# First attention of a four-layer kernel: score matmuls on 32-row groups of the array, value sums of four heads packed into one set of PSUM rows

**Profiler page.** How to read it: one execution, slowest core, us unless ns; L and a number is a source line. 1 busy time by engine, 2 the same in 40 slices (tenths; PEclk the granted TensorE clock), 3 DMA queues, 4 the chain that set the end, 5 groups by cost and what they waited for, 6 DMA issues and landing times. The chain is left out here.

```text
span 3698.6 us, 74718 instructions
## 1 busy us (share of the span) xinstructions
PE 3026.3 (82%) x22307; PEld 2223.6 (60%) x22339; DVE 2118.0 (57%) x5013; ACT 1587.1 (43%) x3405; POOL 623.8 (17%) x609
## 2 busy tenths in 40 slices
PE   2999999999688477379986756968639999999999
PEld 0333333433476433156754545857529999999999
DVE  7888888887364378742155450164555555555554
ACT  1787877878422233132323323513333333333332
POOL 4011110100001166521031041075220000000000
PEclk9999999999899799669997577988869999999999
DMA  5123233131501100031113013431130000000000
GB/s 184 34 92 98 90 94 95 55 93 42 171 20 30 32 24 20 4 133 48 57 50 123 0 66 113 140 91 56 46 103 1 6 6 6 0 6 6 6 6 6
DMA packets 219439, 208.09 MB, mean 56 GB/s; under 512 B 43843, under 2 KB 199136, under 8 KB 219126
## 3 DMA queue, kind: packets, MB, share of 16 engines
q1 hardware_dynamic: 210038, 180.62, 15.9%
q0 software_dynamic: 9216, 25.12, 2.0%
HBM read 130.17 MB, written 79.04 MB: 57 GB/s over the span
## 5 line engine op out<-in xcount | busy, mean ns | idle before, releaser
L675 DVE TENSOR_REDUCE l0a_mx<-l0a_ps_a 128x4 f32<-128x1024 f32 x512 | 610.6, 1219 | 137.3 <-PE l0a_ps_a L537 118.5
L629 ACT ACTIVATE l0a_pr<-l0a_ps_e 128x512 f32<-128x512 f32 x1024 | 601.1, 597 | 132.4 <-PE l0a_ps_e L547 110.1
L547 PE MATMUL l0a_ps_e<-l0a_q,l0a_k 128*128 128x256 bf16 x2048 | 401.3, 280 | 33.1 <-issue 22.7
L3328 DVE SCALAR_TENSOR_TENSOR l3f_sg<-l3f_sg,l3f_wt,l3f_ps_u 128x96 f32<-128x96 f32 x1024 | 252.9, 308 | 303.9 <-ACT l3f_sg L920 303.9
L547 PEld LDWEIGHTS l0a_ps_e<-l0a_q,l0a_k 128*128 128x128 bf16 x2048 | 161.6, 99 | 357.6 <-ACT l0a_pr L629 202.7
L920 ACT ACTIVATE l3f_sg<-l3f_ps_g 128x384 f32<-128x384 f32 x256 | 125.9, 492 | 568.5 <-PE l3f_ps_u L833 568.1
L537 PE MATMUL l0a_ps_a<-l0a_k,l0a_q 128*128 128x512 bf16 x1024 | 323.8, 400 | 10.0 <-DVE l0a_mx L675 8.5
L561 PE MATMUL l0a_ps_o<-l0a_pr,l0a_v 128*5 128x256 f32 x4096 | 316.0, 382 | 2.4 <-ACT l0a_raw L635 0.7
L833 PE MATMUL l3f_ps_g<-l3e_gate,l3f_xt 128*128 128x384 f32 x1536 | 315.9, 340 | 0.0
L833 PE MATMUL l3f_ps_u<-l3e_up,l3f_xt 128*128 128x384 f32 x1536 | 309.4, 335 | 0.0
L833 PE MATMUL l3f_ps_y<-l3e_down,l3f_ht 128*128 128x256 f32 x1536 | 306.0, 295 | 1.2 <-DVEq L985 1.2
(11 more groups left out here) (535 smaller groups left out, 5279.9 us busy)
## 6 DMA issues: line engine op xcount, KB each, us to landing
l0a_q<-l0a_qs SPq DMA_DIRECT2D x128, 96.0 KB
l0a_k<-l0a_ks SPq DMA_DIRECT2D x128, 96.0 KB
slots_in<-zero SPq DMA_DIRECT2D x1, 10240.0 KB, 33.0
l2e_xi<-slots_in SPq DMA_DIRECT2D x80, 128.0 KB, 2.0
slots_out<-l2e_yo SPq DMA_DIRECT2D x80, 128.0 KB, 1.7
l3w_raw<-l_grouped SPq DMA_DIRECT2D x16, 384.0 KB, 3.8
wbuf<-in_L_ffn_W_dram SPq DMA_DIRECT2D x4, 1408.0 KB, 12.4
l0a_ks<-l0a_kp SPq DMA_DIRECT2D x6, 768.0 KB, 3.3
```

What stands on the lines that cost most here:

```text
L547: ins = nc.tensor.matmul(ps_e[g % 2][:, c, :], k_sb[s][:, g, i, c * P:(c + 1) * P], q_sb[s][:, i, :], start=True, stop=True)
L629: nc.scalar.activation(pr[(i % 2) * G + g][:], ps_e[g % 2][:], ACT.Exp).then_inc(e_done, 1)
L675: nc.vector.tensor_reduce(mx[:, :, 2 * gp:2 * gp + 2, i], ps_a[gp][:], AX.X, ALU.max).then_inc(a_free, 1)
L3328: c.step(nc.vector.scalar_tensor_tensor(h[:, cols], sg[:, cols], w.wt[u][:, k:k + 1], ps[:, cols], ALU.mult, ALU.mult))
```

**Starting point.**

| what | value |
|---|---|
| median of three runs | 3702.47 us |
| span of the profiled execution | 3698.6 us |
| first and last pass_e matmul | 103.4 and 943.6 us |
| stretch 100 to 700 us: VectorE busy | 498.8 us |
| the same stretch: L675 reductions, and tiles (16 reductions each) | 360, 22.5 |
| the same stretch: ScalarE waits for pass_e matmuls | 86.6 us |
| the same stretch: L675 waits for pass_a matmuls | 82.2 us |
| share of the granted TensorE clock, 100 to 200 us and 300 to 400 us | 1.00 and 0.95 |

**Computes.**

```python
def _L0_xattn_ref(qkv, y):            # qkv, y: (64, 64, 256)
    N_HEADS = 16
    bs, width, length = qkv.shape
    ch = width // N_HEADS             # 4
    q = qkv.reshape(bs * N_HEADS, ch, length)
    k = v = y.reshape(bs * N_HEADS, ch, -1)
    scale = 1.0 / math.sqrt(math.sqrt(ch))
    weight = jnp.einsum('bct,bcs->bts', q * scale, k * scale)
    weight = jax.nn.softmax(weight.astype(jnp.float32), axis=-1).astype(weight.dtype)
    a = jnp.einsum('bts,bcs->bct', weight, v)
    return a.reshape(bs, -1, length)
...
x = x + _L0_xattn_ref(_layernorm(x, axis=-1), ctx_2048)
```

**Patch.** The zero rows of the key stacks go: the four groups of keys share one 128-row tile, and every score matmul reads only the 24 or 26 rows of its own group. pass_a is cut into matmuls of 256 columns, and the queue alternates pass_e on group g with pass_a on group g ^ 1. The value weights are put into a band of 35 columns, 15 zeros, the 5 columns, 15 zeros; a slice of 20 columns of it puts head j of four into rows 5j to 5j+4 of the column group, so eight matmuls accumulate into one set of rows, and ScalarE copies the sums once per tile. The zeroing of the stacks is left out, and the value bands are zeroed instead. The product with the inverted sums and the addition to x move from VectorE to GpSimd, and VectorE runs one tile further ahead with its maxima. Numerators and denominators go through one buffer in DRAM, with 4 stores per tile instead of 8.

```diff
+    PACK = 4
+    CELL = CH + 1
+    LEAD = (PACK - 1) * CELL
+    BAND = LEAD + PACK * CELL
...
-        zero2 = st.sb("zero2", [2, I, W], BF16)
         one2 = st.sb("one2", [2, I, W], BF16)
-        v5 = [st.sb(f"v5{u}", [P, 2, HT, CH + 1]) for u in range(2)]
+        v5 = [st.sb(f"v5{u}", [P, 2, HT, BAND]) for u in range(2)]
         q_sb = [st.sb(f"q{s}", [P, I, W], BF16) for s in range(QUAD)]
-        k_sb = [st.sb(f"k{s}", [P, G, I, W], BF16) for s in range(QUAD)]
+        k_sb = [st.sb(f"k{s}", [P, I, W], BF16) for s in range(QUAD)]
 
...
-                            sp.dma_start(k_sb[s][r0:r0 + 2, g], one2[:]).then_inc(ones_in, 16)
+                            sp.dma_start(k_sb[s][r0:r0 + 2], one2[:]).then_inc(ones_in, 16)
...
-                    for s in range(1, QUAD):
-                        nc.gpsimd.memset(k_sb[s][:].bitcast(U32), 0).then_inc(stacks_zero, 1)
...
-                        nc.gpsimd.memset(v5[u][:, :, :, CH:CH + 1], 1.0).then_inc(made, 1)
+                        nc.gpsimd.memset(v5[u][:], 0.0).then_inc(made, 1)
+                    pool.wait_ge(made, 7)
+                    for u in range(2):
+                        nc.gpsimd.memset(v5[u][:, :, :, LEAD + CH:LEAD + CELL], 1.0).then_inc(made, 1)
...
-                    for s in range(QUAD):
-                        c.step(nc.vector.memset(q_sb[s][:].bitcast(U32), 0))
-                    c.step(nc.vector.memset(k_sb[0][:].bitcast(U32), 0))
-                    c.join()
-                    vec.sem_inc(stacks_zero, 1)
...
-        raw = [st.sb(f"raw{u}", [P, I, W]) for u in range(2)]
+        raw = [st.sb(f"raw{u}", [P, 2, W]) for u in range(2)]
...
-                        for dst, src in ((q_sb[s][rows], qs), (k_sb[s][rows, g], ks)):
+                        for dst, src in ((q_sb[s][rows], qs), (k_sb[s][rows], ks)):
                             sp.dma_start(dst, src[bass.ds(r, 1), I * CH * g:I * CH * (g + 1), :, s]
                                          .rearrange("o (i c) e w -> (o c e) i w", i=I)).then_inc(qk_loaded[s], 16)
-                        r0 = ROWS * g + KR
-                        sp.dma_start(q_sb[s][r0:r0 + 2], zero2[:]).then_inc(qk_loaded[s], 16)
...
-                        heads = slice(I * g, I * g + I)
-                        sp.dma_start(o_num[u][heads].rearrange("i c w -> c i w"), raw[u][ROWS * g:ROWS * g + CH]).then_inc(o_stored[u], 16)
-                        sp.dma_start(o_den[u][heads].rearrange("i o w -> o i w"), raw[u][ROWS * g + CH:ROWS * g + CH + 1]).then_inc(o_stored[u], 16)
+                        heads = o_rows[u][I * g:I * g + I]
+                        sp.dma_start(heads.rearrange("(k j) c w -> (j c) k w", k=2), raw[u][ROWS * g:ROWS * g + PACK * CELL]).then_inc(o_stored[u], 16)
                     at(sp, o_stored[u], NO * h + NO + 1, alone=True)
                     at(sp, res_done, t + 1)
-                    sp.dma_start(num[u][:], o_num[u].rearrange("h c w -> (h c) w")).then_inc(nd_loaded[u], 16)
-                    sp.dma_start(den[u][:], o_den[u].to_broadcast([HT, CH, W])).then_inc(nd_loaded[u], 16)
+                    sp.dma_start(num[u][:], o_rows[u][:, 0:CH, :]).then_inc(nd_loaded[u], 16)
+                    sp.dma_start(den[u][:], o_rows[u][:, CH:CELL, :].to_broadcast([HT, CH, W])).then_inc(nd_loaded[u], 16)
 
...
+                def residual(t, h, u):
+                    at(pool, den_inverted, t + 1)
+                    xt = flat(env.x[:, bass.ds(t, 1), :])
+                    c.link(nc.gpsimd.tensor_tensor(num[u][:], num[u][:], den[u][:], ALU.mult))
+                    c.link(nc.gpsimd.tensor_tensor(xt, xt, num[u][:], ALU.add))
+                    pool.sem_inc(res_done, 1)
+
                 with pool.Fori(0, AFTER) as r:
...
-                def pass_a(t, r, s, i, gp):
-
-                    if i == 0 and gp == 0:
+                def pass_a(t, r, s, i, g, c):
+
+                    if i == 0 and g == 1 and c == 0:
                         at(pe, qk_loaded[s], NQK * r + NQK)
-                    at(pe, a_free, 16 * t + 2 * i + gp + 1)
-                    for c in range(2):
-                        ins = nc.tensor.matmul(ps_a[gp][:, c], q_sb[s][:, i, c * P:(c + 1) * P],
-                                               k_sb[s][:, 2 * gp:2 * gp + 2, i, :], start=True, stop=True)
-                    ins.then_inc(a_ready, 1)
-
-                def pass_e(t, r, s, i, g):
-
-                    if i == 0 and g == 0:
+                    if g % 2 == 1 and c == 0:
+                        at(pe, a_free, 16 * t + 2 * i + g // 2 + 1)
+                    rows = slice(ROWS * g, ROWS * g + KR)
+                    ins = nc.tensor.matmul(ps_a[g // 2][:, g % 2, c], q_sb[s][rows, i, c * P:(c + 1) * P], k_sb[s][rows, i, :],
+                                           start=True, stop=True)
+                    if g % 2 == 0 and c == 1:
+                        ins.then_inc(a_ready, 1)
+
+                def pass_e(t, r, s, i, g, c):
+
+                    if i == 0 and g == 0 and c == 0:
                         at(pe, m_loaded[s], NM * r + NM + 1)
-                    at(pe, e_done, G * (I * t + i) + g + 1)
-                    for c in range(2):
-                        ins = nc.tensor.matmul(ps_e[g % 2][:, c, :], k_sb[s][:, g, i, c * P:(c + 1) * P], q_sb[s][:, i, :],
-                                               start=True, stop=True)
-                    ins.then_inc(e_ready, 1)
+                    if c == 0:
+                        at(pe, e_done, G * (I * t + i) + g + 1)
+                    rows = slice(ROWS * g, ROWS * g + KR + 2)
+                    ins = nc.tensor.matmul(ps_e[g % 2][:, c, :], k_sb[s][rows, i, c * P:(c + 1) * P], q_sb[s][rows, i, :],
+                                           start=True, stop=True)
+                    if c == 1:
+                        ins.then_inc(e_ready, 1)
 
                 def values(t, u, i, c):
 
 
                     if i == 0 and c == 0:
                         at(pe, v_ready, t + 2)
-                    if i % 2 == 0 and c == 0:
-                        at(pe, o_free, 4 * t + i // 2 + 1)
+                        at(pe, o_free, t + 1)
                     if c == 0:
                         at(pe, e_done, G * (I * t + i) + G + 2)
+                    j = i % PACK
+                    band = slice(LEAD - CELL * j, LEAD - CELL * j + PACK * CELL)
                     for g in range(G):
-                        ins = nc.tensor.matmul(ps_o[ROWS * g:ROWS * g + CH + 1, i % 2, :], v5[u][:, c, I * g + i, :],
-                                               pr[(i % 2) * G + g][:, c, :], start=(c == 0), stop=(c == 1), skip_group_check=True)
+                        ins = nc.tensor.matmul(ps_o[ROWS * g:ROWS * g + PACK * CELL, i // PACK, :], v5[u][:, c, I * g + i, band],
+                                               pr[(i % 2) * G + g][:, c, :], start=(j == 0 and c == 0), stop=(j == PACK - 1 and c == 1),
+                                               skip_group_check=True)
                     if c == 1:
                         ins.then_inc(av_done, 1)
 
...
-                            pass_e(t, r, s, i, g)
-                            if g % 2 == 0 and ahead:
-                                pass_a(t + AHEAD, r2, s2, i, g // 2)
+                            for c in range(2):
+                                pass_e(t, r, s, i, g, c)
+                                if ahead:
+                                    pass_a(t + AHEAD, r2, s2, i, g ^ 1, c)
...
-                def take_o(t, h, u, k):
-                    if k == 0:
-                        at(act, o_stored[u], NO * h + 1)
-                    at(act, av_done, I * t + 2 * k + 4)
-                    nc.scalar.activation(raw[u][:, 2 * k:2 * k + 2, :], ps_o[:], ACT.Copy).then_inc(o_free, 1)
+                def take_o(t, h, u):
+                    at(act, o_stored[u], NO * h + 1)
+                    at(act, av_done, I * t + I + 2)
+                    nc.scalar.activation(raw[u][:], ps_o[:], ACT.Copy).then_inc(o_free, 1)
...
-                            nc.vector.tensor_reduce(mx[:, :, 2 * gp:2 * gp + 2, i], ps_a[gp][:], AX.X, ALU.max).then_inc(a_free, 1)
+                            nc.vector.tensor_reduce(mx[:, :, 2 * gp:2 * gp + 2, i].rearrange("p c g -> p g c"), ps_a[gp][:], AX.X, ALU.max).then_inc(a_free, 1)
...
-                def residual(t, h, u):
-
-                    xt = flat(env.x[:, bass.ds(t, 1), :])
-
-                    def add():
-                        c.link(nc.vector.tensor_tensor(xt, xt, num[u][:], ALU.add))
-                        vec.sem_inc(res_done, 1)
-
-                    def invert():
-                        at(vec, nd_loaded[u], ND * h + ND + 1)
-                        c.step(nc.vector.reciprocal(den[u][:], den[u][:]))
-                    return [invert,
-                            lambda: c.step(nc.vector.tensor_tensor(num[u][:], num[u][:], den[u][:], ALU.mult)),
-                            add,
```

(99 more changed lines are left out.)

**Effect.** The edit cost 5.5% of the run time.

The changed kernel takes 3908.36 us (median of 4 runs, 3904.29 to 3909.33) against 3702.91 us (4 runs): ratio 1.0554, 95% interval 1.0539 to 1.0569. It is 205 us slower. The profiled execution's span is 3907.6 us.

A forecast was written before the change was run, and what follows sets the result against it. TensorE was taken to bound the first attention, with VectorE next. 80 us over 30 tiles and 7 us ahead of the loop made 3702 less 87, less 8 us kept by imperfect overlap: 3622 us, range 3585 to 3670.

The forecast's parts named there:

- TensorE sets the pace at 1.52 us per half step: First attention: TensorE has work nearly all of each half step, which repeats every 1.52 us.
- Row groups run side by side, as column groups do, and 0.4 us of the 1.52 go: First attention: each 0.1 us score matmul hides behind one of the other kind, saving about 0.4 us per half step.
- The value sums keep their time: First attention, TensorE: the value sums keep their columns and their 0.54 us of each half step.
- The tile falls to some 24 us, with VectorE next: First attention: a tile falls from 26.7 to some 24 us, 21.3 of VectorE plus 2.4 that stay; 80 us over 30 tiles.
- The 2.4 us per tile for turns and loop ends: First attention: 26.7 us per tile against 24.3 us for sixteen half steps; the other 2.4 us were to stay.
- The preparation gives 7 us: Ahead of the loop: zeroing goes, where a tiny VectorE operation took 11.08 us beside GpSimd's memsets; 7 us counted as saved.
- The strongest way to slower: no overlap, 3725 us: First attention: row groups do not overlap, weight loads show, maxima scores add about 0.07 us per half step; slower given 0.11.

**Why the prediction was wrong.**

It forecast 3622 us, 80 us less than before, with 3585 to 3670 us as its range; the kernel took 3908 us. (Its own terms, 3702 less 87 plus 8, add up to 3623.) Below, a half step is TensorE's repeating unit: the score matmuls of both kinds (exponential and maxima) for two heads, and half a value sum for four; sixteen make a tile.

**The main cause: TensorE runs the whole first attention at 1.2 GHz instead of 2.4 GHz.** The score matmuls on 24 or 26 rows do not bring its clock up, and 128-row ones do. In the changed kernel the granted clock is 0.50 to 0.52 in every stretch of 100 us from 400 to 1100 us, transposes that the change does not touch take 448 ns instead of 300, and the value sums 0.99 us instead of 0.54. The scores take 0.97 us instead of 0.98: running two at a time gave back only what the clock took, so the 0.44 us by which each half step grew is all in the value sums. With the scores put back on 128 rows, and all else of the change kept, the clock is 0.97, the transposes take 301 ns and the kernel 3731 us: 177 of the 205 us. And with the row groups kept and useless 128-row matmuls added, the kernel took 4297 us with two of 256 columns per half step, where the clock stayed down, but only 4087 us with four of 512 columns, where it came up. More work in less time is what a clock does and what a fixed cost of row groups does not.

Point by point:

- *TensorE sets the pace at 1.52 us per half step.* Right for the kernel before; afterwards it sets it still, at 1.96 us.
- *Row groups run side by side, as column groups do, and 0.4 us of the 1.52 go.* The first half is right: pairs start 0.01 us apart. The 0.4 us did not go, as the scores took 0.97 us for 0.98. At the high clock, seen in the run with four useless matmuls of 512 columns per half step, seven of the eight score matmuls take 0.54 us with the gap ahead of the value sums, which themselves take 0.56 us. An estimate from these two is 1.1 us per half step, the saving that was counted; no run shows the changed kernel at that clock.
- *The value sums keep their time.* This step failed: they took 0.99 us instead of 0.54. The packing is not the reason, as the packed ones take 387 ns each with the scores on 128 rows, against 382 before. The step took the durations of the kernel before as fixed, though they held for 2.4 GHz only and the change took away the very work that had brought TensorE there.
- *The tile falls to some 24 us, with VectorE next.* It rose: 16 half steps of 1.96 us are 31.4 us instead of 24.3, and 7.0 us over 30 tiles are 211 us of the 216 us by which the stage grew. The 2.4 us per tile for turns and loop ends did stay: 332 reductions in 700 us make 33.7 us per tile. VectorE was not the limit: one reduction takes 1222 ns, as before, and from 100 to 800 us they waited 215.4 us for TensorE instead of 97.8.
- *The preparation gives 7 us.* Right in kind, a little small: the stage starts 11.6 us earlier, and the small VectorE operation took 0.88 us instead of 11.08.
- *The strongest way to slower: no overlap, 3725 us.* The time did rise, but not in this way: overlap was there, and the loss came through the clock, which the prediction did not name at all. The profile before had a warning in it: the granted clock was 0.95 instead of 1.00 in stretches with a loop end, so the clock fell there and had to be won back every four tiles.

Why the clock stays down is shown in part. With only the exponential scores of the kernel before on row groups, the stage ran at the high clock for some 110 us, with a half step of 1.73 us; then TensorE stood still for 5.5 us at a loop end, the clock fell to 0.50, and it never came back: 3.00 us per half step to the end of the stage, and 4293 us in the median of four runs. The kernel before stops for 4.0 us at a loop end, and the changed kernel with its scores on 128 rows for 5.5 us; in both the clock falls and is back some 9 and 3 us after TensorE starts again. So in these kernels the clock falls at such a pause, and it is the work after it, not the length of the pause, that decides whether it returns. In the changed kernel it never rose to begin with: every transpose of the values takes its long time, from the first at 54 us to the last, while in the kernel before only the first one does, and the maxima ahead of the loop are row-group matmuls too.

The Trainium skill says in "TensorE: Matmul & The Clock Gate", Part 1: The HAM clock gate, that the low clock is the default state and that activity releases it. The trace agrees with that in kind. The page ties the low state to an idle engine; here the engine was busy 98.75 of 100 us (500 to 600 us) at a granted clock of 0.50, so busy time as the profile counts it is not enough to release the clock, and the measurement decides.

Left open: what it is about row-group matmuls that fails to raise the clock. In the changed kernel the pairing could not be taken out (with both kinds of scores on one row group, matmuls of two groups still ran side by side, and the kernel took 3921 us). Steady pairing is not needed for it, though: with only the exponential scores on row groups they ran one after another but for a few right behind a loop end (two take 0.60 us at the low clock, a pair side by side 0.40), and the clock stayed down all the same. Few rows in use and the changes between row groups and the whole array remain, and no run parts them. Open too: whether the changed kernel would hold the high clock if it once had it; and the 29 us that the rest of the change costs with the scores on 128 rows, of which a good part shows as TensorE waiting for VectorE's reductions (22.4 us from 150 to 900 us instead of 1.6).

**What to carry to other kernels.**

Before shrinking matmuls to row groups, ask what else keeps TensorE's clock up: the zero rows that looked like waste kept the clock up here, and taking them out nearly doubled the time of the value sums beside them (0.54 to 0.99 us). Check the duration of a matmul that the change does not touch, such as a transpose: here it grew by half (300 to 448 ns) at a busy share of 95 to 99%, and that gave the clock away. If row groups are wanted, see first whether the clock comes back after a pause with the work that is left; with row groups for half of the scores only, it did not (4293 us).

**What the runs showed of the hardware.**

- TensorE can be busy 95 to 99% of a stage by the profile and sit at 1.2 GHz throughout. At that level two 256-column score matmuls on different row groups take 0.21 us together, at 2.4 GHz 0.11 us.
- The granted clock of a stretch can read 1.00 where the engine is at the lower level: in the changed kernel to about 360 us, with transposes of 448 ns and the same 1.96 us per half step (180.89 to 182.85) as where it reads 0.50. The Trainium skill warns in "TensorE: Matmul & The Clock Gate", Seeing it yourself, that these events are not to be trusted one by one; this trace bears it out.
- Row groups overlap beyond neighbours in the queue: with both scores of a head on one row group, those of the next group started beside them, 0.21 us a pair, and the time changed by 12 us only (3908 to 3921). In queue order, with one row group taking one matmul at a time, the eight could not have been over in four steps of 0.21 us. The Trainium skill says in "TensorEngine Tiling (Array Packing)", Key Properties, that different tiles can execute in parallel; the trace agrees. It says in "TensorE: Matmul & The Clock Gate", The mechanism, that matmuls start and end in program order; these times speak against that for matmuls of different row groups, though the trace does not name the single matmul.
- Going between 26-row and 128-row matmuls has a price even at the high clock: a half step of 1.73 us against 1.52 us with the same columns, with two changes more in each. It is small beside the clock's.
